# Attention A with its roots taken by GpSimd's power, and the scores of four heads of attention B in one block

**Profile.** How to read it: one execution, slowest core, us unless ns; L and a number is a source line. 1 busy time by engine, 2 the same in 40 slices (tenths; PEclk the granted TensorE clock), 3 DMA queues, 4 the chain that set the end, 5 groups by cost and what they waited for, 6 DMA issues and landing times.

```text
span 149.4 us, 2979 instructions; the slowest of 8 cores (136.6 to 149.4 us)
## 1 busy us (share of the span) xinstructions
PE 141.5 (95%) x939; PEld 116.6 (78%) x939; DVE 91.8 (61%) x347; ACT 86.5 (58%) x255; POOL 79.2 (53%) x104
## 2 busy tenths in 40 slices
PE   6999999989999999999999999999999999999960
PEld 3688544427799898999999887788889889989860
DVE  1147961286656688788678445877653457577582
ACT  3178267887852144556545588666665366876720
POOL 3049943399999759977858751335331233100330
PEclk9999999999888888888888888888888888888885
DMA  5999899238888100000000059920000000000011
GB/s 131 186 294 312 175 266 337 78 97 178 195 215 229 46 0 4 0 2 0 4 0 2 0 157 236 298 88 0 4 0 0 2 0 4 2 0 4 0 35 35
DMA packets 6911, 13.51 MB, mean 90 GB/s; under 512 B 880, under 2 KB 2032, under 8 KB 6640
## 3 DMA queue, kind: packets, MB, share of 16 engines
q1 hardware_dynamic: 6608, 13.06, 32.2%
q10 hardware_dynamic: 288, 0.26, 0.8%
HBM read 13.05 MB, written 0.26 MB: 89 GB/s over the span
## 4 chain that ended last, share of the span: by engine, by line
PE 90%; DVE 4%; ACT 2%; issue 1%; ACTq 0%; DVEq 0%
PE s_bank L1162 10%; PE t_bank L1173 6%; PE o_bank L1192 4%; PE y_bank L1192 4%; PE y_bank L125 4%; PE y_bank L127 4%; PE y_bank L126 4%; PE qk_bank L125 4%; PE v_bank L125 3%; PE v_bank L127 3%; PE qk_bank L126 3%; PE v_bank L126 3%; PE qk_bank L127 3%; PE v_bank L1237 3%; PE qk_bank L1237 3%; PE y_bank L1268 3%
## 5 line engine op out<-in xcount | busy, mean ns | idle before, releaser
L414 POOL TENSOR_TENSOR w_lo<-stage,w_hi 128x512 fp32r<-128x512 f32 x24 | 29.9, 1285 | 14.6 <-ACT w_hi L473 14.6
L544 ACT ACTIVATE pt_b<-t_bank 128x128 f32<-128x128 f32 (+1 forms) x32 | 10.6, 330 | 27.2 <-PE t_bank L1173 26.9
L428 POOL TENSOR_TENSOR arena<-arena,rows_b 128x256 f32<-128x256 f32 x16 | 10.0, 622 | 23.0 <-DVE rows_b L756 23.0
L750 DVE CUSTOM_DVE_ANT_0 arena<-s_bank,consts 128x128 f32<-128x128 f32 (+1 forms) x32 | 11.3, 354 | 13.6 <-issue 7.6
L421 POOL TENSOR_TENSOR w_lo<-stage,w_hi 128x256 fp32r<-128x256 f32 x16 | 11.8, 735 | 10.1 <-ACT w_hi L480 10.1
L521 ACT ACTIVATE arena<-arena,rows_b 128x128 f32<-128x128 f32 (+1 forms) x32 | 14.4, 449 | 3.4 <-DVE rows_b L750 3.4
L739 DVE SCALAR_TENSOR_TENSOR qk_ring<-qk_bank,cols,consts 128x256 f32<-128x256 f32 x32 | 13.2, 476 | 5.0 <-PE qk_bank L127 5.0
L439 POOL TENSOR_TENSOR rot<-qk_ring 128x384 f32<-128x384 f32 x16 | 16.2, 1010 | 0.0
L473 ACT ACTIVATE w_hi<-stage 128x512 fp32r<-128x512 f32 x24 | 13.9, 630 | 0.9 <-DMA stage<-w_b_dram 0.9
L739 DVE SCALAR_TENSOR_TENSOR qk_ring<-v_bank,cols,consts 128x256 f32<-128x256 f32 x32 | 13.2, 475 | 0.0
L1173 PE MATMUL t_bank<-consts,arena 128*128 128x128 f32 x48 | 12.7, 322 | 0.2 <-ACT arena L528 0.2
(11 more groups left out here) (298 smaller groups left out, 409.5 us busy)
## 6 DMA issues: line engine op xcount, KB each, us to landing
stage<-w_b_dram SPq DMA_DIRECT2D x32, 256.0 KB, 4.5
arena<-w_moe_dram SPq DMA_DIRECT2D x2, 1024.0 KB, 10.5
qk_ring<-rows_dram SPq DMA_DIRECT2D x1, 640.0 KB, 4.9
consts<-consts_dram SPq DMA_DIRECT2D x1, 392.0 KB, 7.1
arena<-w_a_dram SPq DMA_DIRECT2D x2, 144.0 KB, 4.0
arena<-xt_dram SPq DMA_DIRECT2D x1, 256.0 KB, 3.4
xs<-x_dram SPq DMA_DIRECT2D x1, 256.0 KB, 5.7
arena<-w_out_a_dram SPq DMA_DIRECT2D x1, 256.0 KB, 6.2
```

What stands on the lines that cost most here:

```text
L414: pool.tensor_tensor(w_lo[:, region(c)], stage[c % NSTAGE][:, :], w_hi[:, region(c)].bitcast(F32), ALU.subtract).then_inc(w_lo_done, 1)
```

**Starting point.**

| what | value |
|---|---|
| median of 3 runs | 151.35 us (151.24 to 151.36) |
| profiled execution: its time, its span | 151.14 us, 149.4 us |
| granted TensorE clock, cores 0 and 1 / cores 2 to 7 | 0.997, 0.995 / 0.855 to 0.861 |
| span of cores 0 and 1 / cores 2 to 7 | 137.2, 136.6 us / 148.8 to 149.4 us |
| busy over the span: PE, DVE, ACT, POOL | 95%, 61%, 58%, 53% |
| chain of waits, share of PE | 90% |
| 20.00 to 30.00 us: PE busy, clock | 9.75 us, 1.00 |
| 30.00 to 36.00 us: PE busy, clock | 5.04 us, 1.00 |
| 36.00 to 42.00 us: PE busy, clock | 6.00 us, 0.89 |
| 42.00 to 80.00 us, each stretch | all of it, 0.81 |
| 80.00 to 90.00 and 90.00 to 100.00 us | 9.83 and 9.86 us, 0.81 |
| 100.00 to 138.00 us, each stretch | all of it, 0.81 |
| 138.00 to 149.40 us: PE busy, clock | 6.46 us, 0.74 |
| one 128x1 step on POOL (L134, at 140.18 us) | 0.34 us |
| POOL's work L414, one chunk of 128x512, mean | 1285 ns |

**Computes.**

```python
def _L0_attn_ref(x, Wq, Wk, Wv, Wo):              # attention A: 16 heads of 16, 4 key/value heads
    att = jnp.where(mask, einsum(q, k) * scale, -jnp.inf)   # window of 128 and 4 sink tokens
    return (softmax(att) @ v) @ Wo.T

def _L0_ffn_ref(hidden_states, ...):
    a = _attention(_layernorm(hidden_states, ln1_w, ln1_b), ...)   # attention B: 16 heads of 128, rope, causal
    h = hidden_states + a
    m = _moe(_layernorm(h, ln2_w, ln2_b), ...)    # 4 experts, the top 2 are mixed
    return h + m

x = _layernorm(x + _L0_attn_ref(x, ...))
x = _layernorm(x + _L0_ffn_ref(x, ...))
```

**Change tried.**

- Attention A: the residual x goes into the output projection's bank by a matmul with the identity (`start_from_x`); the layernorm has four instructions on VectorE, and its root is one `pow` on GpSimd, placed behind weight chunks 10 and 14. `split_ht(0)` comes before `normalise_a(1)`. One idle matmul (`keep_warm`) is gone, `transpose_x1(0)` comes earlier, and `project_v(0, 0)` is cut in two around `transpose_heads(1)`.
- ScalarE: chunk 10 moves up to step 3, `split_ht_high(0)` moves ahead of two weight chunks.
- Attention B, tile 1: two score pairs are issued together every fourth step, in one block of eight matmuls into both halves of the two banks; maxima wait for the whole block; transposes, weighing, splits and projections of tile 1 come one step later; two value projections move from steps 12 and 13 to 13 and 15.
- Last layernorm: `pow` on GpSimd instead of ScalarE's root, a reciprocal and a correction. Biases are added one expert earlier.

```diff
+def head_at(s, lag):
+    j = s - lag
+    return [j] if 0 <= j < H else [j - 1] if H < j <= NJ else []
...
+        def scores_at(j):
+            tile = JOBS[j][0]
+            at = j % FOUR // 2 * T if tile else 0
+            return s_bank[j % 2][:, at:at + P * (tile + 1)]
...
+                def power_of_a(tile):
+                    pool.wait_ge(half_set, 1)
+                    pool.wait_ge(ln_done["a"], tile * LNA_COUNT + 3)
+                    work = ln["a", tile][2]
+                    pool.tensor_tensor(work[:, 1:2], work[:, 0:1], minus_half[:, :], ALU.pow).then_inc(power_a, 1)
...
                 for c in range(O_AT):
                     split_low(c)
+                    if c in POWER_AFTER:          # {10: 0, 14: 1}
+                        power_of_a(POWER_AFTER[c])
...
+                pool.wait_ge(last_ln, 4)
+                pool.tensor_tensor(last_root[:, 1:2], last_root[:, 0:1], minus_half[:, :], ALU.pow).then_inc(last_power, 1)
...
+                act.wait_ge(cols_in, 16)
+                split_ht_high(0)
                 for c in ACT_LATE[0]:
                     split_high(c)
-                act.wait_ge(cols_in, 16)
-                split_ht_high(0)
...
-                for e in (2, 3):
-                    gelu(1, e)
+                gelu(1, 2)
                 act.activation(comb_rows[0:E, :], y_bank[0][0:E, 0:P], ACT.Copy).then_inc(comb_done, 1)
-                act.activation(warm[:, 1:2], warm[:, 0:1], ACT.Sqrt)
...
+                gelu(1, 3)
...
+                def layernorm_a(tile):
+                    (stats, mv, work), done, n = ln["a", tile], ln_done["a"], tile * LNA_COUNT
+                    src = y_bank_a[tile][:, 0:C]
+                    dve.wait_ge(y_a, tile + 1)
+                    dve.bn_stats(stats, src).then_inc(done, 1)
+                    dve.bn_aggr(mv, stats).then_inc(done, 1)
+                    dve.tensor_scalar(work[:, 0:1], mv[:, 1:2], 1.0 + EPS, EPS * EPS, ALU.mult, ALU.add).then_inc(done, 1)
+                    dve.wait_ge(power_a, tile + 1)
+                    dve.tensor_scalar(xn[:, tile, :], src, mv[:, 0:1], work[:, 1:2], ALU.subtract, ALU.mult).then_inc(done, 1)
...
-                    dve.wait_ge(scores_b, j + 1)
+                    dve.wait_ge(scores_b, j - j % FOUR + FOUR if tile else j + 1)
...
-                    dve.wait_ge(last_sqrt, 1)
-                    dve.reciprocal(u, u).then_inc(last_ln, 1)
-                    dve.tensor_scalar(w, u, u, neg, ALU.mult, ALU.mult).then_inc(last_ln, 1)
-                    dve.tensor_scalar(y, w, 3.0, u, ALU.add, ALU.mult).then_inc(last_ln, 1)
-                    dve.tensor_scalar(mix[:, 1, :], mix[:, 1, :], mv[:, 0:1], y, ALU.subtract, ALU.mult).then_inc(last_ln, 1)
+                    dve.tensor_scalar(last_root[:, 0:1], mv[:, 1:2], EPS, None, ALU.add).then_inc(last_ln, 1)
+                    dve.wait_ge(last_power, 1)
+                    dve.tensor_scalar(mix[:, 1, :], mix[:, 1, :], mv[:, 0:1], last_root[:, 1:2], ALU.subtract, ALU.mult)\
+                       .then_inc(last_ln, 1)
...
+                def start_from_x(tile):
+                    pe.matmul(y_bank_a[tile][:, 0:C], ident, xs[:, tile, :], start=True, stop=False, skip_group_check=True)
...
-                keep_warm(t_bank, T)
+                transpose_x1(0)
                 transpose_to_tokens(1)
-                transpose_x1(0)
+                start_from_x(1)
+                project_v(0, 0, (0,))
                 transpose_heads(1)
+                project_v(0, 0, (1,))
                 project_out_a(1)
-                project_v(0, 0)
...
-                    if 0 <= s < NJ and s % 2 == 0:
+                    if 0 <= s < H and s % 2 == 0:
                         score_pair(s)
+                    if H <= s < NJ and s % FOUR == 0:
+                        score_pair(s)
+                        score_pair(s + 2)
...
-                    if 0 <= s - LAG_T < NJ:
-                        transpose_job(s - LAG_T)
+                    for j in head_at(s, LAG_T):
+                        transpose_job(j)
...
-ACT_EARLY, ACT_AT = [range(0, 4), range(4, 5), range(5, 9)], {3: (9,), 7: (10,), 11: (11, 12)}
+ACT_EARLY, ACT_AT = [range(0, 4), range(4, 5), range(5, 9)], {3: (9, 10), 11: (11, 12)}
-V1_AT = [-3, -1, 12, 13]
+V1_AT = [-3, -1, 13, 15]
```

More of the change, by code:

```diff
@@ L111 @@
 LAG_NORM, LAG_T, LAG_PV, LAG_SPLIT, LAG_O = 1, 2, 3, 4, 5
+FOUR = 4
+def head_at(s, lag):
+    j = s - lag
+    return [j] if 0 <= j < H else [j - 1] if H < j <= NJ else []
 NSTAGE = 8
@@ L115 @@
 LN_COUNT, LNX_COUNT = 10, 8
-LNO_COUNT = 8
+LNA_COUNT, LNO_COUNT = 4, 5
+POWER_AFTER = {10: 0, 14: 1}
 O_POOL_FROM = 4
@@ L143, in rsqrt_guess, with layernorm_stage @@
     return dve.tensor_scalar(y.bitcast(I32), neg_var.bitcast(I32), -0.5, float(RSQRT_GUESS), ALU.mult, ALU.add)
-def layernorm_stage(dve, stage, tile, src, dst, ln, done, dve_passed, count=None, twice=False):
+def layernorm_stage(dve, stage, tile, src, dst, ln, done, dve_passed):
     stats, mv, work = ln
@@ L152, in layernorm_stage @@
     if stage > 0:
-        dve.wait_ge(done, tile * (count or LN_COUNT) + stage)
+        dve.wait_ge(done, tile * LN_COUNT + stage)
     if stage == 0:
@@ L159, in layernorm_stage @@
     elif stage == 2:
-        gain, eps = (1.0 + EPS, EPS * EPS) if twice else (1.0, EPS)
-        ins = dve.tensor_scalar(neg_var, mv[:, 1:2], -VAR_SCALE * gain, -VAR_SCALE * eps, ALU.mult, ALU.add)
+        ins = dve.tensor_scalar(neg_var, mv[:, 1:2], -VAR_SCALE, -VAR_SCALE * EPS, ALU.mult, ALU.add)
     elif stage == 3:
@@ L309, in build @@
                              "stored", "dve_passed"))
-        comb_zeroed, eps_done, half_down, half_mixed, last_ln, last_sqrt = (
-            sem(n) for n in ("comb_zeroed", "eps_done", "half_down", "half_mixed", "last_ln", "last_sqrt"))
+        comb_zeroed, half_down, half_mixed, last_ln, last_power, power_a, half_set = (
+            sem(n) for n in ("comb_zeroed", "half_down", "half_mixed", "last_ln", "last_power", "power_a", "half_set"))
         be2_rows, comb_rows = stage[3][:, 0:C], stage[4][:, 0:P]
-        last_stats, last_root = sb("last_stats", [P, 2, 6]), sb("last_root", [P, 5])
+        last_stats, last_root = sb("last_stats", [P, 2, 6]), sb("last_root", [P, 2])
+        minus_half = sb("minus_half", [P, 1])
         x_view = x.rearrange("(t p) c -> p t c", p=P)
@@ L495, in copy_x1 @@
                 def copy_x1(tile):
-                    act.wait_ge(ln_done["a"], LN_COUNT * (tile + 1))
+                    act.wait_ge(ln_done["a"], LNA_COUNT * (tile + 1))
                     act.activation(xs[:, tile, :], y_bank_a[tile][:, 0:C], ACT.Copy).then_inc(res_done, 1)
@@ L614, in _ @@
                     split_high(c)
-                for s in range(V1_AT[0], NJ + LAG_SPLIT):
-                    if 0 <= s - LAG_SPLIT < NJ:
-                        split_ot_high(s - LAG_SPLIT)
-                    if 0 <= s - LAG_T < NJ:
-                        copy_pt_job(s - LAG_T)
+                for s in range(V1_AT[0], NJ + LAG_SPLIT + 1):
+                    for j in head_at(s, LAG_SPLIT):
+                        split_ot_high(j)
+                    for j in exps_at(s)[0]:
+                        exp_job(j)
+                    for j in head_at(s, LAG_T):
+                        copy_pt_job(j)
                     if 0 <= s - LAG_NORM < H:
                         normalise(s - LAG_NORM)
-                    if 0 <= s < NJ:
-                        exp_job(s)
+                    for j in exps_at(s)[1]:
+                        exp_job(j)
                     if 0 <= s - O_SPLIT_AT < H:
@@ L682, in normalise_a @@
                        .then_inc(o_done_a, 1)
[L684 to L692, removed]
+                def layernorm_a(tile):
[3 more added lines that the diff above has]
+                    dve.bn_stats(stats, src).then_inc(done, 1)
+                    dve.wait_ge(done, n + 1)
+                    dve.bn_aggr(mv, stats).then_inc(done, 1)
+                    dve.wait_ge(done, n + 2)
+                    dve.tensor_scalar(work[:, 0:1], mv[:, 1:2], 1.0 + EPS, EPS * EPS, ALU.mult, ALU.add).then_inc(done, 1)
+                    dve.wait_ge(power_a, tile + 1)
+                    dve.tensor_scalar(xn[:, tile, :], src, mv[:, 0:1], work[:, 1:2], ALU.subtract, ALU.mult).then_inc(done, 1)
                 def layernorm_x1(tile, n):
@@ L747, in max_job @@
                         dve.wait_ge(pt_psum_b, j - NPROBS_B + 1)
-                    dve.wait_ge(scores_b, j + 1)
+                    dve.wait_ge(scores_b, j - j % FOUR + FOUR if tile else j + 1)
                     dve.sem_inc(dve_passed, 1)
-                    dve.tensor_tensor_reduce(probs_b[:, i, 0:n], s_bank[j % 2][:, 0:n], mask_b[tile], -SCALE_B, -MASKED,
+                    dve.tensor_tensor_reduce(probs_b[:, i, 0:n], scores_at(j), mask_b[tile], -SCALE_B, -MASKED,
                                              ALU.add, ALU.min, neg_max_b[:, i:i + 1]).then_inc(masked_b, 1)
@@ L848, in mix_expert @@
```

(96 more changed lines are left out.)

20 lines of the change are left out of this document (6 added, 14 removed).

**Predicted.** The prediction took TensorE, busy from 42 to about 144 us at clock 0.81, as the bound (chain of waits 90% TensorE). 151.35 - 0.7 - 0.9 - 0.5 = 149.25 us, forecast as 149.3 us, range 147.8 to 151.1 us.

**After the run.** New time over old: 0.9437, so faster.

The changed kernel took 142.96 us (median of 10 runs) beside 151.29 us for the kernel before (10 runs); the ratio is 0.9437, 95% interval 0.9412 to 0.9461. The forecast was 149.3 us, range 147.8 to 151.1. The verdict is "faster", and it comes from TensorE's granted clock, not from less work or fewer waits.

A forecast was written before the change was run, and what follows sets the result against it.

The forecast's parts named there:

- three savings of tenths of a microsecond: Layernorm of attention A 0.7 us, tile 1 of attention B 0.9 us, last layernorm 0.5 us, taken off 151.35 us.
- Leaving the clock where it was: TensorE, about 42 to 144 us: busy almost without a break at a granted clock of 0.81.
- The start: Attention A: shorter layernorm lets the value projection start about 1.6 us earlier; 0.7 us kept after tile 1's work moves behind.
- GpSimd's queue: Attention A: must finish before the second power; slower case, power 2 us each, chunks slip, about 152.5 us; slower chance 0.09.
- The four-head blocks: Attention B, tile 1: four of eight turnovers vanish, 1.2 us, less 0.3 us given back; 0.9 us remain.
- The saving in turnovers: Attention B, tile 1: some 0.3 us turnover per score pair, four of eight vanish, 1.2 us.
- what is given back: Attention B: tile 1's one-step gap and the later last head may cost 0.3 us.
- The end: Last layernorm, aggregate's end to last scaling: 1.17 us becomes 0.7 us with a 0.34 us power, 0.5 us saved.

**Why the prediction was wrong.**

**The clock.** The forecast took the 0.81 at which the kernel before ran from about 42 us on as given for the changed kernel too, and on top of it summed three savings of tenths of a microsecond, 2.1 us in all. Leaving the clock where it was is the step that failed. The main cause of the measured 8.3 us (151.29 to 142.96 us) is that the changed kernel mostly keeps TensorE's full clock where the kernel before fell to 0.81 near 38 us. The number that shows it: in one execution of the kernel before, cores with the clock at 0.997 and 0.995 took 137.2 and 136.6 us, the six at 0.855 to 0.861 took 148.8 to 149.4 us; in three of ten executions on another chip, with full clock everywhere, the unchanged kernel took 139.08 to 139.49 us, less than the changed kernel ever did (141.52 us at least). The first fact could be read before the forecast: two cores of eight ran 12 us faster with the same program. That the kernel came out faster, as forecast, is luck: it did so by a cause that is no term of the sum, and the terms of the sum came to a loss. The Trainium skill, page "TensorE: Matmul & The Clock Gate", section "Seeing it yourself", names a peak-current limit that takes TensorE to 13/16 of its clock. The trace agrees with the size (13/16 is 0.8125; the kernel before was granted 0.81 from 42 to 138 us). It differs in the extent: the page has it take a whole die, while here cores 2 and 3 lost the clock (mean 0.855) and cores 0 and 1 of their die kept it (0.997 and 0.995); the measurement decides.

**What in the change keeps it.** The attention A part (short layernorm, the new order around it), on the one chip where this could be seen: alone it kept the clock in 7 of 7 executions where the kernel before lost it in 7 of 10, and the four-head blocks alone lost it in 3 of 6. That also fits the time of the fall, 38.5 us, before any block. It isn't full protection: the whole change lost it in 2 of the 11 executions beside the 151.29 us. Which half of that part does it, the short layernorm or the new order, is open. The short layernorm without the order lost the clock in 1 of 25 executions and the order without the short layernorm in 0 of 8, but the kernel before, on those chips, in only 1 of 40. That a limit of current or power lies behind it is not shown by any run, and how work ahead of 38 us can decide the clock of the next 100 us stays open.

**The change at equal clock: forecast -2.1 us, measured +2.6 us** (the whole change 142.07 us beside 139.43 us for the kernel before on a chip where both kept the clock, ratio 1.0205, 1.0146 to 1.0263). Term by term:

- The start was to give 0.7 us. The short layernorm of tile 0 was priced nearly right in its total (2.13 us beside 2.0 foreseen), although a power takes 0.56 and not 0.34 us, and the value projection started 2.2 us earlier. Of that TensorE still had 1.0 us when it came to the first scores. But GpSimd, in order, had waited 1.29 us for tile 1's variance between two weight chunks, so TensorE waited 1.32 us for its rotation, and the first scores came at 50.95 us, where a full-clock core of the kernel before had them at 50.57. With this part alone the kernel took 139.99 us, 0.5% over the kernel before at full clock; on another chip it was 0.2% under it. The forecast named GpSimd's queue as a risk and gave it too little. At 0.81 TensorE comes later to that point (52.19 us in the kernel before), so there the wait may be small or absent; no trace of the changed kernel at 0.81 shows it.
- The four-head blocks were to give 0.9 us, and with them alone the kernel was 1.7% slower (1.0136 to 1.0207), some 2.3 us (141.7 beside 139.42 us). The saving in turnovers (TensorE going from scores to full-height matmuls and back) is real but small: 0.21 us a block at full clock, 0.8 us for four, instead of 1.2; at 0.81 no run shows it. The mis-sized term was what is given back, 0.3 us: VectorE's maxima now wait for all four heads (idle 1.06 us ahead of one block's first maximum, 1.49 us ahead of another's), bunch up, and TensorE waits for them and for the low parts behind them; TensorE's waits between 84 and 123 us grew from 0.7 to 2.8 us on core 0. These waits and the saving make +1.3 us; the other 1.0 of the 2.3 us isn't put to a cause.
- The end was to give 0.5 us and by its rows gave 0.3 (0.87 instead of 1.17 us), the power's 0.56 instead of 0.34 us being the difference; no run had it alone.

**A second fall of the clock.** The slowest core of the changed kernel (core 1) took 141.2 us, the others 139.3 to 139.8. Its windows (start:end, then busy us of PE, PEld, DVE, ACT and POOL, the granted clock, DMA share and GB/s), then two of core 2 in the same execution:

```profile
90.00:92.00 2.00, 1.04 (x7) 0.83 (x7) 1.96 (x11) 1.59 (x6) 1.23 (x2) 1.00 0.96 283
92.00:93.00 1.00, 0.62 (x3) 0.41 (x3) 0.93 (x7) 0.46 (x2) 0.00 (x0) 1.00 1.00 385
93.00:94.00 1.00, 0.82 (x6) 0.83 (x8) 0.87 (x7) 0.60 (x2) 0.11 (x1) 0.73 0.66 279
94.00:95.00 1.00, 1.00 (x8) 0.95 (x6) 0.00 (x0) 0.00 (x0) 1.00 (x2) 0.50 0.14 57
...
90.00:92.00 2.00, 1.06 (x8) 0.82 (x7) 1.96 (x13) 1.47 (x5) 1.23 (x2) 1.00 0.94 283
92.00:93.00 1.00, 0.62 (x3) 0.41 (x3) 0.93 (x5) 0.62 (x3) 0.00 (x0) 1.00 0.86 287
```

On core 1 TensorE was busy for 1.66 of 3 us, waiting for VectorE's results, and then the clock stood at 0.50, the 1.2 GHz level, while the next block of scores took 3.54 us instead of 2.00. That is 1.5 us. Core 2 was busy for 1.68 of the same 3 us and kept 1.00, so the waits go ahead of the fall but don't decide it alone; what does is open. In six of the nine executions of that comparison in which no core fell to 0.81 for good, some core has a mean clock of 0.987 or 0.988 and a span of 140.8 to 141.2 us, and they took 142.80 to 143.09 us; the other three took 142.18 to 142.36. Only one of them has a trace, so that the fall is the same in all six is not shown. The same page of the Trainium skill, section "What's actually happening", says that the array's clock is gated to 1.2 GHz unless activity releases it; the trace agrees with the level.

**What to carry to other kernels.**

Look at the clock of every core before pricing anything: if cores with the same program differ by 12 us, the first question about a change is whether it moves the clock, and a forecast needs a case for each. Judge a change on cores or executions of equal clock too; a kernel can win 5.6% in one comparison and be 2% slower in itself. Here the attention A part alone (139.99 us) brought the clock's gain, and the four-head blocks, 2.3 us slower than pairs at full clock, only gave some of it back. And gathering work to save turnovers on the fullest engine makes its consumers wait for the last piece: price that wait against the saving, and at full clock too: there the blocks lost 2.3 us, and on cores at a mean clock of 0.86 about 1 us.

**What the runs showed of the hardware that was not expected.**

- The fall to 0.81 is a matter of the chip and the execution, by pairs of cores: the same kernel took the 151 us of the lower clock in 10 of 10 executions of the first comparison, and lost its clock in 7 of 10, 1 of 13, 0 of 8 and 0 of 19 beside the experiments; on the chips of the last two counts the clock was at 0.81 only for a stretch that ended near 60 us, with TensorE as busy after it as in it (141.0 us in all, where the kernel with full clock took 139.4 us on other chips).
- On one chip, a change of the work ahead of the fall went with full clock in 7 of 7 executions, beside 3 of 10 without it.
- The fall to 0.50 took one core of eight after TensorE had been busy for 1.66 of 3 us, and left alone another that had been busy for 1.68 of the same 3 us.
- GpSimd's power on 128x1 elements takes 0.55 to 0.56 us, its other steps of that size 0.26 to 0.34 us.
